# Router logits by four column quadrants, a 128-row bias selector, and another order of work in front of the first score

**Trace summary.** The page is one execution under the profiler, slowest core; times in us unless marked ns, Lnnn a source line. Parts: engine busy times, 40 slices in busy tenths (PEclk is TensorE's granted clock), DMA queues, the critical chain, the costliest instruction groups (busy, mean ns, idle before and its releaser), DMA issues. The chain is left out here.

```text
span 2014.2 us, 36393 instructions
## 1 busy us (share of the span) xinstructions
PE 1849.1 (92%) x12793; PEld 1544.1 (77%) x12793; DVE 1337.8 (66%) x3002; ACT 1122.8 (56%) x2503; POOL 985.7 (49%) x648
## 2 busy tenths in 40 slices
PE   2899999999999999999669999999999999999996
PEld 2677777777777777777458888888888888888885
DVE  2577677667766776776364444577778777777773
ACT  2877778787777888778223333344343443444442
POOL 1134443344434333443445000267787777778875
PEclk8999999999999999999679999999999999999998
DMA  4434554554455455444245222365555555555542
GB/s 123 117 104 139 158 159 140 147 155 130 123 164 154 136 153 152 131 132 117 74 146 191 94 93 91 121 186 143 130 151 158 157 138 139 144 158 158 156 126 34
DMA packets 143347, 272.92 MB, mean 135 GB/s; under 512 B 15680, under 2 KB 94656, under 8 KB 138176
## 3 DMA queue, kind: packets, MB, share of 16 engines
q1 hardware_dynamic: 113024, 228.84, 36.8%
q0 software_dynamic: 30144, 41.77, 10.3%
HBM read 143.85 MB, written 76.36 MB: 109 GB/s over the span
## 5 line engine op out<-in xcount | busy, mean ns | idle before, releaser
L748 DVE CUSTOM_DVE_ANT_0 pf<-bank,bias_q 128x512 f32<-128x512 f32 x512 | 350.6, 687 | 270.3 <-PE bank L425 260.2
L1025 POOL TENSOR_TENSOR wl<-raw,wh 128x1024 fp32r<-128x1024 f32 x120 | 309.4, 2770 | 319.6 <-DVE wh L1290 319.6
L1316 DVE TENSOR_TENSOR al<-am,ah 128x512 fp32r<-128x512 f32 x220 | 323.7, 1471 | 153.7 <-ACT ah L1258 153.7
L552 ACT ACTIVATE pf<-pf,nmax 128x512 f32<-128x512 f32 x512 | 373.7, 730 | 44.9 <-DVE nmax L748 43.5
L1168 PE MATMUL fbank<-xh,wh 128*128 128x512 f32 x880 | 348.0, 396 | 12.3 <-DVE xl L1305 12.3
L1258 ACT ACTIVATE ah<-am 128x512 fp32r<-128x512 f32 x220 | 139.1, 632 | 380.3 <-DVE am L1314 380.3
L1169 PE MATMUL fbank<-xl,wh 128*128 128x512 f32 x880 | 348.0, 395 | 0.0
L1170 PE MATMUL fbank<-xh,wl 128*128 128x512 f32 x880 | 347.8, 395 | 0.0
L435 PE MATMUL bank<-ident,pf 128*128 128x128 f32 x2048 | 314.8, 276 | 18.2 <-ACT pt L540 18.0
L540 ACT ACTIVATE pt<-bank 128x512 f32<-128x512 f32 x512 | 307.6, 601 | 15.6 <-PE bank L435 15.1
L435 PEld LDWEIGHTS bank<-ident,pf 128*128 128x128 f32 x2048 | 256.4, 142 | 74.0 <-issue 23.1
(11 more groups left out here) (177 smaller groups left out, 3341.3 us busy)
## 6 DMA issues: line engine op xcount, KB each, us to landing
raw<-in_w_all SPq DMA_DIRECT2D x39, 1536.0 KB, 8.2
stack<-qk SPq DMA_DIRECT2D x384, 128.0 KB, 2.4
xb<-xg_dram SPq DMA_DIRECT2D x39, 520.0 KB, 4.1
adj_i<-in_adj SPq DMA_DIRECT2D x32, 512.0 KB, 5.3
xn<-in_x SPq DMA_DIRECT2D x16, 512.0 KB, 5.0
xn_dram<-xn SPq DMA_DIRECT2D x16, 512.0 KB, 3.1
xp<-in_x SPq DMA_DIRECT2D x16, 512.0 KB, 6.2
xnp<-xn_dram SPq DMA_DIRECT2D x16, 512.0 KB, 7.2
```

Of the source, the lines that this page charges most:

```text
L552: act.activation(pf[i][:, :], pf[i][:, :], ACT.Exp, bias=nmax[:, i:i + 1], scale=-1.0, accum_out=den[:, g, tq, j:j + 1]).then_inc(p_exp, 1)
L748: dve.tensor_tensor_reduce(pf[r][:, :], S[p % 2][:, :], bias_q[1 - par][:, tq, :], -SCALE, -3.0 * MASKED, ALU.add, ALU.min, nmax[:, r:r + ...
L1025: pool.tensor_tensor(wl[s][:, c], raw[s][:, c], f32(wh[s][:, c]), ALU.subtract).then_inc(s_wl, 1)
L1316: dve.tensor_tensor(al[s][:, m, :], am[m % 2][:, :], f32(ah[s][:, m, :]), ALU.subtract).then_inc(s_al, 1)
```

**Timings so far.**

| what | value |
|---|---|
| device time, three runs | 2014.9, 2017.6, 2019.1 us |
| profiled execution: its time, its span | 2015.94 us, 2014.2 us |
| TensorE, VectorE, ScalarE, GpSimd busy over the span | 92%, 66%, 56%, 49% |
| 100 to 300 us: TensorE, VectorE, ScalarE busy | 185.05, 141.22, 154.89 of 200 us |
| 500 to 502, 502 to 508, 508 to 510 us: granted clock | 0.80, 0.50, 0.99 |
| 100 to 300, 300 to 500, 500 to 700, 700 to 900 us: granted clock | 0.98, 0.99, 0.97, 0.99 |
| score out of PSUM on VectorE (L748), x512 | 687 ns each |
| exponential on ScalarE (L552), transposes copied out (L540), x512 each | 730 ns, 601 ns |
| low part of Q or K on VectorE (L610) | 0.69 us |
| head copies (stack<-qk) ahead of batch 0's scores, x12 | 7.84 us of issue from 36.12 us on |

**Computes.**

```python
# x: (16, 512, 256) f32, adj: (16, 512, 512) int
xn = layernorm(x)
q, k, v = xn @ Wq.T, xn @ Wk.T, xn @ Wv.T           # 8 heads of 32
scores = where(adj != 0, q @ k.T / sqrt(32), -inf)
c = softmax(scores) @ v
gate = sigmoid(concat([c, xn]) @ Wg.T + bg)
x1 = x + gate * xn + (1 - gate) * c
flat = layernorm(x1).reshape(8192, 256)
w, idx = top_k(softmax(flat @ router_w), 2)         # router_w: (256, 8)
w = w / sum(w)
out = x1 + sum over the 2 experts of w * ((silu(flat @ Wg_e) * (flat @ Wu_e)) @ Wd_e)
         + (silu(flat @ Sg) * (flat @ Su)) @ Sd
```

**Patch.** Router: the weights (256 x 8, widened with zeros to 32 columns, rw_wide) become the stationary operand, and the tokens stream. Each of the four tiles of 128 tokens goes to its own quadrant of 32 output partitions. ScalarE copies the 128x128 result out (lgt), a new unit M0 transposes it, and ScalarE copies the logits out as before. L0 now stands at position 1, M0 at 3, and VectorE's choice, mark and weights of the router two or three positions later. Banks go round by the unit's running number.

Gate bias: the selector has 128 rows, two of ones and the rest of zeros, instead of two rows.

Batch 0: VectorE does the norm in place of GpSimd; the adjacency's first half is turned into a mask behind the norm, the second after P1; the weights' low parts for Q, K, V are split ahead of P0's low part, and the other preparation moves behind K0; the second adjacency load no longer stands behind the norm's store; the odd heads' copies go through ScalarE's queue. The diff, cut to its core:

```diff
-UNIT_AT = {"L0": 0, "Q1": 2, "K1": 4, "V0": 6, "V1": 8, "C0": 10, "C1": 11, "R0": 12, "Z0": 14, "Z1": 15, "Z2": 16,
+UNIT_AT = {"L0": 1, "Q1": 2, "M0": 3, "K1": 4, "V0": 6, "V1": 8, "C0": 10, "C1": 11, "R0": 12, "Z0": 14, "Z1": 15, "Z2": 16,
            "Z3": 17, "P0": 18, "P1": 19, "Q0": 22, "K0": 24, "X0": 29, "X1": 30}
-HALVES = "LQKV"
-
-ACT_AT = {"exp": 5}
-DVE_AT = {"choose": 3, "mark": 4, "weigh": 6, "place": 14, "stat": 8, "var": 9, "bias0": 11, "bias1": 16, "gate": 19,
+HALVES = "QKV"
+
+ACT_AT = {"exp": 7}
+DVE_AT = {"choose": 5, "mark": 6, "weigh": 9, "place": 14, "stat": 8, "var": 9, "bias0": 11, "bias1": 16, "gate": 19,
           "x1": 20, "stat2": 21, "var2": 23}
 POOL_AT = {"diff": 8, "x1": 10, "rstd": 12, "xn": 13, "rstd2": 24, "xn2": 25}
 SCATTER_AT = {17: [0, 1], 18: [2, 3], 19: [4], 20: [5], 21: [6], 22: [7]}
...
-            return (late(b) if kind in "RL" else att if kind == "V" or name in ("Q1", "K1") else
+            return (late(b) if kind in "RLM" else att if kind == "V" or name in ("Q1", "K1") else
                     post if kind in "CZX" else pre)
...
-        def bank(par, name):
-            return G[ORDER.index(name) % 3]
+        def bank(b, name):
+            return G[unit(b, name) % 3]
...
+        def first(b):
+
+            return isinstance(b, int) and b == -1
+
+        def send_head(eng, r):
+
+            m, j = r // HPT, r % HPT
+            for rows, (a, c) in enumerate([(QH, KH), (QL, KH), (QH, KL)]):
+                eng.dma_start(f32(stack[DK * rows:DK * rows + DK, r, :, :]),
+                              f32(qk[DK * j:DK * j + DK, m, a:c + 1:c - a, :])).then_inc(s_ref[r], 16)
...
-                    sp.wait_ge(s_xn, B * NT + NT)
-                    sp.dma_start(xn_t[B] if isinstance(B, int) else
-                                 xn_t[bass.ds(B, 1)].rearrange("o p i d -> p (o i) d"),
-                                 xn[:, :, :]).then_inc(s_xnst, 16)
+                    if not first(b):
+                        sp.wait_ge(s_xn, B * NT + NT)
+                        sp.dma_start(xn_t[B] if isinstance(B, int) else
+                                     xn_t[bass.ds(B, 1)].rearrange("o p i d -> p (o i) d"),
+                                     xn[:, :, :]).then_inc(s_xnst, 16)
...
+                    refs(B, unit(b, "K0") + 1, range(0, GRP, 2) if first(b) else range(GRP))
+                    if first(b):
+                        sp.wait_ge(s_xn, NT)
+                        sp.dma_start(xn_t[0], xn[:, :, :]).then_inc(s_xnst, 16)
...
-                    if isinstance(b, int) and b == -1:
-                        pe.wait_ge(s_set, 7)
+                    if first(b) and piece == 0:
+                        pe.wait_ge(s_lo, 2)
...
-                    pe.matmul(o[:, 0:D], ones2[0:2, :], bg2[0:2, :], start=True, stop=False)
+                    pe.matmul(o[:, 0:D], pick2[:, :], bg2[:, :], start=True, stop=False)
...
                 elif name[0] == "L":
                     pe.wait_ge(g_free, unit(b - 1, "X1") + 1)
                     zt = z[:, :, :].rearrange("p i d -> p (i d)")
-                    for i in (2 * piece, 2 * piece + 1):
-                        for kf in range(KF):
-                            last = pe.matmul(o[:, E * i:E * i + E], zt[:, N * kf + P * i:N * kf + P * i + P],
-                                             rw[:, kf, :], start=kf == 0, stop=kf == KF - 1)
+                    for kf in range(KF):
+                        for i in range(NT):
+                            last = pe.matmul(o[DK * i:DK * i + DK, 0:P], rw_wide[:, kf, :],
+                                             zt[:, N * kf + P * i:N * kf + P * i + P], start=kf == 0, stop=kf == KF - 1)
+                elif name[0] == "M":
+                    pe.wait_ge(g_free, unit(b, "L0") + 1)
+                    last = pe.transpose(o[:, 0:P], lgt[:, :], ident[:, :])
...
                 act.wait_ge(g_full, unit(b, name) + 1)
-                if name[0] in "ZL":
+                if name[0] in "ZLM":
                     act.wait_ge(g_free, unit(b, name))
                 if name[0] == "P":
...
+                    act.wait_ge(g_full, unit(b - 1, "M0") + 1)
+                    act.activation(lgt[:, :], o[:, 0:P], ACT.Copy).then_inc(g_free, 1)
+                elif name[0] == "M":
                     act.wait_ge(s_rt, (b - 2) * RT)
-                    act.activation(lg[:, :, :], o[:, 0:NT * E].rearrange("p (i e) -> p i e", e=E),
+                    act.activation(lg[:, :, :], o[:, 0:P].rearrange("p (i c) -> p i c", c=DK)[:, :, 0:E],
                                    ACT.Copy).then_inc(g_free, 1)
...
+                        if first(b) and p == UNIT_AT["P0"] + 1:
+                            act.wait_ge(s_w, 80)
+                            act.activation(wqkv_h[:, 0, :], zf[:, 0:3 * D], ACT.Copy).then_inc(s_set, 1)
+                            act.activation(wqkv_h[:, 1, :], df[:, 0:3 * D], ACT.Copy).then_inc(s_set, 1)
+                        if first(b) and p == UNIT_AT["P1"] + 2:
+                            act.activation(wg_h[:, :, :], x1[:, :, :], ACT.Copy).then_inc(s_set, 1)
...
+                    act.wait_ge(g_free, unit(b, "K0") + 1)
+                    for r in range(1, GRP, 2):
+                        send_head(act, r)
...
-            dve.memset(f32(ones2[:, :]), 1.0).then_inc(s_set, 1)
+            dve.memset(f32(pick2[:, :]), 0.0).then_inc(s_pick, 1)
+            dve.wait_ge(s_pick, 1)
+            dve.memset(f32(pick2[0:2, :]), 1.0).then_inc(s_set, 1)
+            dve.memset(rw_wide[:, :, :], 0.0).then_inc(s_pick, 1)
+
+            def split_qkv():
+
+                dve.wait_ge(s_set, 3)
+                dve.tensor_tensor(wqkv_l[:, 0, :], zf[:, 0:3 * D], f32(wqkv_h[:, 0, :]), ALU.subtract).then_inc(s_lo, 1)
+                dve.tensor_tensor(wqkv_l[:, 1, :], df[:, 0:3 * D], f32(wqkv_h[:, 1, :]), ALU.subtract).then_inc(s_lo, 1)
...
+                dve.wait_ge(s_pick, 2)
+                dve.tensor_copy(rw_wide[:, :, 0:E], rw[:, :, :]).then_inc(s_pick, 1)
...
+            def scores_mask(b, par, k):
+
+                B = b + 1
+                dve.wait_ge(s_adj, B * 32 + 16 * k + 16)
+                if not isinstance(b, int) or b >= 1:
+                    dve.wait_ge(s_done, b * POS)
+                dve.tensor_scalar(bias_q[par][:, 2 * k:2 * k + 2, :], adj_i[:, :, :], 0.0, MASKED,
+                                  ALU.is_equal, ALU.mult).then_inc(s_bias, 1)
+
+            def first_batch():
+
+                dve.wait_ge(s_x, 16)
+                statistics(xn, stats, s_stat, 0, range(NT))
+                variance(stats, mv, vr, s_stat, 0)
+                dve.wait_ge(s_rstd, 1)
+                for i in range(NT):
+                    dve.tensor_scalar(xn[:, i, :], xn[:, i, :], mv[:, i, 0:1], rstd[:, i:i + 1],
+                                      ALU.subtract, ALU.mult).then_inc(s_xn, 1)
+                scores_mask(-1, 0, 0)
...
-                dve.wait_ge(g_free, unit(A + 2, "L0") + 1)
+                dve.wait_ge(g_free, unit(A + 2, "M0") + 1)
...
+                            if p == UNIT_AT["P0"] - 3:
+                                first_batch()
+                            if p == UNIT_AT["P0"] + 1:
+                                split_qkv()
+                            if p == UNIT_AT["P1"] + 2:
+                                scores_mask(b, par, 1)
+                            if p == END_AT["K0"] + 3:
+                                prepare()
+                            continue
...
-                    if pre and p == POOL_AT["xn"]:
+                    if pre and p == POOL_AT["xn"] and not first(b):
```

More of the change, by code:

```diff
@@ L108, in attention_phase @@
         bg2 = sb("bg2", [P, D], F32R)
-        ones2 = sb("ones2", [P, P], F32R)
+        pick2 = sb("pick2", [P, P], F32R)
         rw = sb("rw", [P, KF, E])
+        rw_wide = sb("rw_wide", [P, KF, DK])
+        lgt = sb("lgt", [P, P])
         ident_b = sb("ident_b", [P, P], BF16)
@@ L176, in attention_phase @@
         s_half = sem("s_half")
+        s_pick = sem("s_pick")
         s_held_pe, s_held_dve, s_held_pool, s_held_sp = (sem(f"s_held_{e}") for e in ("pe", "dve", "pool", "sp"))
@@ L272, in refs @@
                 for r in heads:
-                    m, j = r // HPT, r % HPT
                     sp.wait_ge(g_free, unit_done)
-                    for rows, (a, c) in enumerate([(QH, KH), (QL, KH), (QH, KL)]):
-                        sp.dma_start(f32(stack[DK * rows:DK * rows + DK, r, :, :]),
-                                     f32(qk[DK * j:DK * j + DK, m, a:c + 1:c - a, :])).then_inc(s_ref[r], 16)
+                    send_head(sp, r)
             def body(b, par, att, pre, post):
@@ L330, in body @@
                         sp.nop().then_inc(s_held_sp, 1)
-                    refs(B, unit(b, "K0") + 1, range(GRP))
+                    refs(B, unit(b, "K0") + 1, range(0, GRP, 2) if first(b) else range(GRP))
+                    if first(b):
+                        sp.wait_ge(s_xn, NT)
```

(27 more changed lines are left out.)

**Estimate beforehand.** TensorE, busy 185.05 of 200 us during attention, was taken as the bound. Start 12.5, clock dips 13 and net batch gain 3, less 2 for a late x, gave 26.5 us off 2017.6: 1991 us, range 1974 to 2005.

**After the run.** Run time went up by 1.6%.

The changed kernel took 2050.3 us (median of 8 runs, 2044.4 to 2054.6) against 2017.9 us for the kernel before (10 runs): a ratio of 1.0161, 95% interval 1.0140 to 1.0182. It is slower by 32 us, or 1.6%. The profiled execution is another one; it took 2042.96 us, a little less than any of the eight, with a span of 2041.2 us.

The account below looks back on a forecast made before the run.

Parts of the forecast that it names:

- The stop at score 5: Position 5: M0's evacuation waits for Q1, released behind score 5; ScalarE and transposes stand about 2.4 us a batch.
- the four terms given for it: Stop at position 5, each batch: score 0.7, low part 0.7, a further 0.25, evacuation 0.6 us; given as about 2.4.
- what the router's new form gives: Router in attention: 1.8 us a batch saved by the new operations, and 13 us of half-clock dips gone.
- The clock's part: Behind the router's narrow matmuls: about eight half-clock dips, 1.7 to 3.4 us each, 13 us in all, would go.
- The operation's part: Router's matmuls in column quadrants, with a transpose added and the wait for z gone: 1.8 us a batch saved.
- Its own terms: Router, each batch: old matmuls 0.9 + 1.3 us and z wait 0.6 go; quadrants about 0.5 and transpose 0.3 come.
- The bias: Gate bias: two-row matmul delays the next by 0.32 instead of 0.12 us; saving 0.2 x 4 = 0.8 us a batch.
- The start: Batch 0: norm on VectorE, adjacency wait and constants off Q's path, Q near 19.1 us; 12 to 13 us earlier.
- The strongest case against the forecast: Position 5's stop drops TensorE's clock every batch: 54 us of dips instead of 13, about 2045 us; slower given 0.08.

Follow-up runs that it names:

- the early start alone: Kernel before with only the change's batch 0 parts (norm on VectorE, masks, splits, preparation, stores, heads' copies): 2003.7 us, ratio 0.9924.

**Why the prediction was wrong.**

The forecast was 1991 us, range 1974 to 2005, with 8% for slower. Measured were 2050.3 us. Below, a position is one of the 32 places in a batch, each with one score; a step is the time from the start of one score matmul to the start of the next, and "step 5" begins with score 5; sums are over the 16 batches of one profiled execution of each kernel.

**The main cause of the measured loss is an order of release.** The new unit M0, which transposes the router's logits, is copied out by ScalarE at position 4, and may be released only after Q1, the second half of the Q projection, which VectorE releases behind the mask of score 5. ScalarE stands for up to 4.8 us, and TensorE behind it. Steps 5 and 6 cost 56.1 us more over 16 batches. With this one wait put into the kernel before, and nothing else, it took 2072.4 us, 52 us more than the 2020.0 us that it took without the wait in the same runs. With M0 copied out two positions later (and VectorE's choice of experts one later), the changed kernel took 2016.4 us, and with the router's weights moved too, 1991.7 us.

**The stop at score 5: seen, and under-priced.** The prediction named this wait, the engine and the position, and gave it 2.4 us a batch, 38 us in all. TensorE's wait was 2.3 to 2.7 us, so the single stop was priced well, although the four terms given for it (0.7, 0.7, 0.25, 0.6) add up to 2.25. Steps 5 and 6 cost 56.1 / 16 = 3.5 us a batch. The rest is mostly the clock: in 8 of 16 batches score 6, the first behind the stop, took 0.63 us instead of the 0.40 us that it took in every batch before. In the other eight the two steps grew by 2.6 to 2.9 us, in these eight by 3.9 to 5.1 us, 14 us more in all. The Trainium skill's page "TensorE: Matmul & The Clock Gate", in the section "Architectural detail: the array is 16× 32×32, not 1× 128×128", has ScalarE and VectorE take their instructions strictly in order. The trace agrees: ScalarE idled 4.75 us up to 524.73 us of the trace, although the transposes that it would copy next were finished at 520.14.

**A step that failed: the moved VectorE work had no term.** The prediction put nothing down for the router's choice, marks and weights, which moved to later positions. The five operations of the weights, 0.63 us, now stood between the variance, itself 1.37 us long, and the mask of score 10, which frees the bank of score 12. TensorE waited 1.55 us for score 12 instead of 0.92, and in 6 of the 14 batches that have both this router work and attention score 12 then took 0.63 to 0.80 us instead of 0.50. This cost 25.4 us in steps 11 to 13. With only these five operations moved to position 12, the changed kernel took 2024.6 us, and the 25.4 us were 0.1.

**The term that missed by most: what the router's new form gives.** Forecast were 1.8 us a batch less, the quadrants' matmuls at 0.5 us, and 13 us of half-clock stretches gone; steps 0 to 4 were to give about 42 us. The matmuls took 0.65 us, and step 0, which no longer holds any of them, fell from 2.45 to 0.96 us, 20.5 us in all. Steps 1 to 4 gave back 7.6 us, so 13 us were left instead of 42. The clock's part was near: with the wait alone in the kernel before, where the slow stretches at the router also went, steps 1 to 4 fell by 10.4 us. The operation's part was not. Its own terms (0.9 + 1.3 + 0.6, less 0.5 and 0.3) make 2.0 and not 1.8 us, and it was counted for 16 batches, where 14 have this router work during attention. And 11.1 us between 100 and 940 us went into a new wait of TensorE for the copies of the heads' Q and K that the scores read, which the kernel before did not show; with the early start alone that wait was not there either, so TensorE probably reached these scores too early for their copies. What took the rest was not separated. The half clock did leave the router: before, score 2 took 0.6 us or more in 5 of these 14 batches, and now in none. But it came back behind the new waits, at score 6 and at score 12: the granted clock from 100 to 900 us was 0.97 instead of 0.98. The same page of the Trainium skill says, in "Part 3: Packing small matmuls — row/col tiling", that column tiles of one array run at the same time, with a measured gain of 2.38 for three of them. The trace agrees in kind: the sixteen matmuls start in groups of four, the four of a group within 0.02 us of each other and the groups 0.11 to 0.13 us apart, and took 0.65 us together. Four transposes of 128 columns, which start 0.11 us apart, took 0.60 us; at their pace sixteen would have taken some 1.9 us, an estimate from these rows.

**The bias: right in kind, too small.** 0.8 us a batch was forecast, and the four steps with gate units, 14 to 17, gave 20.9 us, 1.4 us for each of 15 batches. In the trace of one batch the two-row matmul not only held back the next one by 0.32 us (0.21 now), it also started 0.52 us behind the start of the transposes ahead of it (529.87 and 530.39), where the new one starts after 0.35 us (545.93 and 546.28).

**The start: right, by two errors that cancel, which is luck.** Forecast were 12 to 13 us. The first score came 13.0 us sooner, and the early start alone took 17 us off the kernel before (2003.7 us against 2021.2 in the same runs). The first Q matmul came at 14.59 us and not near 19.1, because VectorE's statistics no longer stood behind ScalarE's wait for all weights and began at 4.84 instead of 10.00 us. Against that, the first score came 6.15 us behind the issue of the copies, and not 3.8.

**The strongest case against the forecast was near what came.** The prediction gave 2045 us for it, from the same stop and a clock that falls behind it in every batch. The number was near, the chance of 8% far too low. It was near in part by luck: the clock fell behind the stop in 8 of 16 batches and not in all, and the weights' place and the router's missing gain, which that case did not have, made up for it.

The error, from the steps: all steps of attention together were to change by -16 us and changed by +48, which is 64 us. The stop was 18 us dearer (56.1 against 38), the weights cost 25 us that had no term, steps 0 to 4 with the router gave 29 us less, and the bias gave 8 us more.

**What to carry to other kernels.**

When units are released in one order by two engines, a new unit must be followed to its release: which engine releases the unit ahead of it, and behind which of its other work. Here, copying a result out two positions later was worth 34 us, more than the some 17 us that the new forms of router and bias gave together. And work moved to make room is a term of the sum like work that is added: look at what stands ahead of it on the engine where it lands, above all if that engine feeds the critical one at every step.

**What the runs showed of the hardware.**

- The length of one idle time does not tell whether TensorE's clock falls behind it. The stop of 2.4 us at position 5 is the same in nearly all batches of the changed kernel, and score 6 ran at half clock in 8 of 16; with the wait alone in the kernel before, behind a stop of 2.3 us, in 12 of 16. The wait of 1.55 us ahead of score 12 was followed by a slow score in 6 of 14 batches. A wait of 0.92 us at the same place was followed by none of 14 in the kernel before, and one of 0.90 to 0.92 us by 4 of 14 with M0, the choice and the weights all moved later, where TensorE had also waited 1.14 us instead of 0.57 ahead of score 11. So the earlier waits may count too; that was not settled.
- One wait of ScalarE a batch that moves no data cost 52 us of 2020. The router's new matmuls and transpose take 0.65 and 0.27 us a batch, some 13 us in 14 batches.
- The same heads' copies, issued on two queues, brought the first score 6.15 us behind their issue, against 3.82 us on one queue. What else was in flight differed, so the number of queues is not shown to be the cause. The fourth score still came 13.6 us sooner.
